# A hybrid attention block: the output gate on GpSimd, and half of the closing projection inside the unit loop

### What is the reference?

```python
o = jnp.einsum('bhqk,bhkd->bhqd', attn, v)          # 16 heads of 8
o = jnp.transpose(o, (0, 2, 1, 3)).reshape(B, T, C)
g_o = jax.nn.sigmoid(x @ W_go.T)
return o * g_o @ W_o.T
...
(x - m) / jnp.sqrt(v + eps)                         # layer norm of the sum
...
logits = tokens @ router_w.T
```

### Which lines change?

GpSimd multiplies each unit's outputs by the gates, 32 columns at a time, seven iterations after the unit's own. In iteration 62 TensorE transposes the first batch's 8 gated tiles and ScalarE copies them to XNT; in iteration 63 TensorE projects them; at the start of iteration 64 VectorE adds the residual and takes the statistics of groups 0 and 1. The two steps get two PSUM banks each from `spread_banks`. After the loop the norms of groups 0 and 1 come first, and only groups 2 and 3 are transposed, projected and added there. The reciprocal and normalization of all groups stay after the loop.

```diff
-LAG_BIAS, LAG_MAX, LAG_ROWS, LAG_PV, LAG_OUT = 1, 2, 3, 4, 5
+ROWS_STEP, RESID_STEP = NU - AHEAD, NU - AHEAD + 1
+LAG_BIAS, LAG_MAX, LAG_ROWS, LAG_PV, LAG_OUT, LAG_GATE = 1, 2, 3, 4, 5, 7
...
+            if r == 6 and j in (ROWS_STEP, RESID_STEP):
+                fills += [("rows" if j == ROWS_STEP else "resid", 0)]
...
# GpSimd
+            def gate(j):
+                pair, qt = UNITS[j]
+                b, hi = divmod(pair, IDX_HEADS)
+                cols = XN[:, b * QT + qt, HPI * HD * hi:HPI * HD * (hi + 1)]
+                pool.wait_ge(o_ready, j + 1)
+                pool.tensor_tensor(cols, OALL[:, pair, qt, :], cols, ALU.mult).then_inc(gated, 1)
...
+                if j >= LAG_GATE:
+                    gate(j - LAG_GATE)
+            for j in range(NU + LAG_MAX - LAG_GATE, NU):
+                gate(j)
...
# ScalarE
+                    if r == 6 and j == ROWS_STEP:
+                        for g in range(GROUPS // 2):
+                            act.wait_ge(rows_ready, g + 1)
+                            act.copy(XNT[:, 512 * g:512 * g + 512], PS[:, BANK_OF["rows", 0] + g, :]).then_inc(rows_taken, 1)
...
-            act.wait_ge(xn_ready, TILES * 4)
-            for g in range(GROUPS):
-                transposed(3, g)
-            for g in range(GROUPS):
-                deviations(3, g)
-                transposed(4, g)
+            act.wait_ge(gated, NU)
+            deviations(3, 0)
+            deviations(3, 1)
+            transposed(3, 2)
+            transposed(3, 3)
+            transposed(4, 0)
+            transposed(4, 1)
+            deviations(3, 2)
+            deviations(3, 3)
+            transposed(4, 2)
+            transposed(4, 3)
...
# TensorE
+            def first_rows():
+                emptied("rows", 0)
+                pe.wait_ge(gated, NU // BATCH)
+                for g in range(GROUPS // 2):
+                    for a in range(4):
+                        ins = pe.transpose(PS[:, BANK_OF["rows", 0] + g, P * a:P * a + P], XN[:, 4 * g + a, :], ident[:, :])
+                    ins.then_inc(rows_ready, 1)
+            def project_rows(bank, g):
+                for a in range(4):
+                    t = 4 * g + a
+                    ins = mm(PS[:, bank, P * a:P * a + P], XNT[:, P * t:P * t + P], wbT[:, 7, :])
+                return ins
+            def first_resid():
+                emptied("resid", 0)
+                for g in range(GROUPS // 2):
+                    pe.wait_ge(rows_taken, g + 1)
+                    project_rows(BANK_OF["resid", 0] + g, g).then_inc(resid_ready, 1)
...
+                    if r == 6 and j == ROWS_STEP:
+                        first_rows()
+                    if r == 6 and j == RESID_STEP:
+                        first_resid()
...
-            for g in range(GROUPS):
+            for g in range(GROUPS // 2, GROUPS):
                 transposes(3, g)
-            for g in range(GROUPS):
+            for g in range(GROUPS // 2, GROUPS):
                 after_act(("xT", 3, g))
                 k = bk.fill(pe, ("res", 1, g))
...
+                project_rows(k, g).then_inc(ps_ready, 1)
...
# VectorE
+                if j == NU:
+                    for g in range(GROUPS // 2):
+                        dve.wait_ge(resid_ready, g + 1)
+                        xs = X[:, 4 * g:4 * g + 4, :]
+                        dve.tensor_tensor(xs, PS[:, BANK_OF["resid", 0] + g, :].rearrange("p (a d) -> p a d", d=D), xs, ALU.add
+                                          ).then_inc(resid_taken, 1)
+                        dve.wait_ge(resid_taken, g + 1)
+                        statistics(3, g)
...
-            for t in range(TILES):
-                b, kb = t // QT, t % QT
-                dve.tensor_tensor(XN[:, t, :].rearrange("p (n c) -> p n c", n=IDX_HEADS),
-                                  OALL[:, b * IDX_HEADS:(b + 1) * IDX_HEADS, kb, :],
-                                  GO[:, t, :].rearrange("p (n c) -> p n c", n=IDX_HEADS), ALU.mult).then_inc(xn_ready, 1)
-            for g in range(GROUPS):
-                residual(1, g)
-                statistics(3, g)
-                if g:
-                    normalize(3, g - 1)
-            normalize(3, GROUPS - 1)
+            normalize(3, 0)
+            normalize(3, 1)
+            residual(1, 2)
+            statistics(3, 2)
+            residual(1, 3)
+            statistics(3, 3)
+            normalize(3, 2)
+            normalize(3, 3)
```

More of the change, by code:

```diff
@@ L116, in spread_banks @@
     for k, what in enumerate(fills):
-        n = 2 if what[0] == "logits" else 1
+        n = 2 if what[0] in ("logits", "rows", "resid") else 1
         b = min(range(5 - n), key=lambda b: max(since[b:b + n]))
@@ L350, in hybrid_block @@
             sem("st_ready"), sem("prob_ready"), sem("pv_step"), sem("ot_ready"), sem("ft_ready"), sem("fin_step"), sem("o_ready"))
+        gated, rows_ready, rows_taken = sem("gated"), sem("rows_ready"), sem("rows_taken")
+        resid_ready, resid_taken = sem("resid_ready"), sem("resid_taken")
         res_ready, out_stored = sem("res_ready"), sem("out_stored")
@@ L357, in plan_xt @@
                 bk.add(("xT", k, g), "act")
-        def plan_residual(k):
-            for g in range(GROUPS):
-                bk.add(("res", k, g), "dve")
         def plan_ffn(f):
@@ L446, in hybrid_block @@
         freed_before_units = {e: bk.count[e] for e in ("act", "dve")}
-        plan_xt(3)
-        plan_residual(1)
+        for g in range(GROUPS // 2, GROUPS):
+            bk.add(("xT", 3, g), "act")
+        for g in range(GROUPS // 2, GROUPS):
+            bk.add(("res", 1, g), "dve")
         plan_xt(4)
@@ L1170, in transposes @@
             def transposes(k, g):
-                pe.wait_ge(xn_ready, TILES * k + 4 * g + 4)
+                if k == 3:
+                    pe.wait_ge(gated, NU)
+                else:
+                    pe.wait_ge(xn_ready, TILES * (k if k < 3 else 3) + 4 * g + 4)
                 b = bk.fill(pe, ("xT", k, g))
@@ L1405, in emptied @@
                 for before, k in HELD_BY[kind, n]:
-                    pe.wait_ge({"first": mx_read, "step": gain_ready, "logits": expk_ready}[before], k + 1)
+                    if before in ("rows", "resid"):
+                        pe.wait_ge(rows_taken if before == "rows" else resid_taken, GROUPS // 2)
+                    else:
+                        pe.wait_ge({"first": mx_read, "step": gain_ready, "logits": expk_ready}[before], k + 1)
+            def first_rows():
[15 more added lines that the diff above has]
+                    project_rows(BANK_OF["resid", 0] + g, g).then_inc(resid_ready, 1)
             def indexer(j):
@@ L1528, in _ @@
             pe.wait_ge(o_ready, NU)
-            for g in range(GROUPS):
+            pe.wait_ge(rows_taken, GROUPS // 2)
+            pe.wait_ge(resid_taken, GROUPS // 2)
+            for g in range(GROUPS // 2, GROUPS):
                 transposes(3, g)
-            for g in range(GROUPS):
+            for g in range(GROUPS // 2, GROUPS):
                 after_act(("xT", 3, g))
                 k = bk.fill(pe, ("res", 1, g))
[L1535 to L1538, removed]
+                project_rows(k, g).then_inc(ps_ready, 1)
             ffn(1, 4, 0)
@@ L1825, in _ @@
             dve.wait_ge(o_ready, NU)
-            dve.wait_ge(sg_ready, 3 * TILES)
-            for t in range(TILES):
-                b, kb = t // QT, t % QT
-                dve.tensor_tensor(XN[:, t, :].rearrange("p (n c) -> p n c", n=IDX_HEADS),
-                                  OALL[:, b * IDX_HEADS:(b + 1) * IDX_HEADS, kb, :],
-                                  GO[:, t, :].rearrange("p (n c) -> p n c", n=IDX_HEADS), ALU.mult).then_inc(xn_ready, 1)
-            for g in range(GROUPS):
-                residual(1, g)
-                statistics(3, g)
-                if g:
-                    normalize(3, g - 1)
-            normalize(3, GROUPS - 1)
+            normalize(3, 0)
[6 more added lines that the diff above has]
+            normalize(3, 3)
             ffn(1)
```

### Where does the old version spend its time?

How to read it: one execution, slowest core, us unless ns; L and a number is a source line. 1 busy time by engine, 2 the same in 40 slices (tenths; PEclk the granted TensorE clock), 3 DMA queues, 4 the chain that set the end, 5 groups by cost and what they waited for, 6 DMA issues and landing times. The chain is left out here.

```text
span 856.6 us, 17730 instructions
## 1 busy us (share of the span) xinstructions
PE 655.2 (76%) x5739; PEld 370.7 (43%) x5818; DVE 647.3 (76%) x1936; ACT 483.9 (56%) x1020; POOL 445.9 (52%) x799
## 2 busy tenths in 40 slices
PE   5953497578988897897897897897897898631992
PEld 4752274233443443443443443443444454631671
DVE  4369131697999999999999999999999983684231
ACT  4347033267765776676676676676676675353231
POOL 4406575075888886554554455455455450025663
PEclk9975599699998999999999999999999999655897
DMA  8700511466000521400300400300300004101514
GB/s 265 312 1 29 144 48 38 121 210 109 2 2 1 118 92 57 79 2 2 79 2 2 80 2 2 71 10 2 75 6 2 2 1 153 46 10 49 142 36 119
DMA packets 48754, 54.06 MB, mean 63 GB/s; under 512 B 4996, under 2 KB 37812, under 8 KB 48404
## 3 DMA queue, kind: packets, MB, share of 16 engines
q1 hardware_dynamic: 45268, 46.37, 19.8%
q0 software_dynamic: 3392, 6.51, 2.4%
HBM read 27.52 MB, written 19.84 MB: 55 GB/s over the span
## 5 line engine op out<-in xcount | busy, mean ns | idle before, releaser
L1783 DVE MAX8 top<-W1s 128x8 f32<-128x1024 f32 (+7 forms) x256 | 194.4, 760 | 8.9
L1088 ACT ACTIVATE W2s<-PS 128x512 f32<-128x512 f32 x288 | 168.9, 595 | 51.3 <-PE PS L1150 48.5
L1785 DVE MATCH_REPLACE8 W1s<-top,W1s 128x1024 f32<-128x1024 f32 (+7 forms) x256 | 190.0, 742 | 0.0
L1150 PE MATMUL PS<-arena 128*128 128x256 bf16 (+7 forms) x896 | 182.1, 284 | 8.7 <-issue 4.3
L1798 DVE CUSTOM_DVE_ANT_0 larger<-PS,GAIN 128x512 bf16<-128x512 f32 (+7 forms) x256 | 108.6, 448 | 23.2 <-PE PS L1150 13.7
L1150 PE MATMUL PS<-W2s,VA 128*9 128x128 f32 x2304 | 111.3, 276 | 12.3 <-ACT W2s L1088 11.2
L1096 ACT ACTIVATE GAIN<-PS 128x512 f32<-128x512 f32 (+4 forms) x176 | 91.4, 519 | 35.3 <-DVE mx L1798 20.8
L1150 PEld LDWEIGHTS PS<-arena 128*128 128x128 bf16 (+1 forms) x896 | 86.2, 110 | 47.3 <-issue 3.5
L692 POOL DMA_INDIRECT BACK<-arena x74 | 70.3, 951 | 42.4 <-issue 19.3
L1150 PE MATMUL PS<-ident_b,BIAS 128*128 128x512 bf16 x210 | 81.1, 386 | 2.3 <-ACT W2s L1088 2.0
L811 POOL CAST mh<-mx 128x4 bf16<-128x4 f32 x64 | 12.9, 201 | 133.0 <-DVE mx L1798 132.7
(11 more groups left out here) (201 smaller groups left out, 1165.2 us busy)
## 6 DMA issues: line engine op xcount, KB each, us to landing
arena<-stacks SPq DMA_DIRECT2D x32, 192.0 KB
W1s<-in_L_ffn_W_dram SPq DMA_DIRECT2D x2, 2048.0 KB, 8.8
big<-big SPq DMA_DIRECT2D x32, 128.0 KB, 2.3
stacks<-arena SPq DMA_DIRECT2D x8, 384.0 KB, 2.8
XS<-arena SPq DMA_DIRECT2D x2, 1290.0 KB, 11.8
XNI<-BACK SPq DMA_DIRECT2D x8, 256.0 KB, 4.0
stacks<-arena SPq DMA_DIRECT2D x8, 256.0 KB, 3.1
arena<-XS SPq DMA_DIRECT2D x14, 129.0 KB, 2.7
```

The lines of the kernel that those rows point to most:

```text
L1088: act.activation(PROB[n % 4], PS[:, 4 + n % 2, :], ACT.Exp, scale=HD ** -0.5).then_inc(prob_ready, 1)
L1150: return pe.matmul(out_, lhsT, rhs, start=start, stop=stop, skip_group_check=True)
L1783: dve.max(top8[:, :], kv).then_inc(top_step, 1)
L1785: dve.match_replace(kv, top8[:, :], kv, TAKEN).then_inc(top_step, 1)
```

### What were the times without the change?

| | |
|---|---|
| median of 3 runs | 858.42 us (857.46 to 860.47) |
| the profiled execution | 858.43 us, span 856.6 us |
| busy share | PE 76%, DVE 76%, ACT 56%, POOL 52% |
| 210 to 300 us: PE, DVE, ACT, POOL busy | 76.94, 85.59, 58.75, 73.96 us of 90 |
| 500 to 600 us: PE, DVE, ACT, POOL busy | 83.78, 94.66, 66.79, 53.30 us of 100 |
| 714 to 724 us: PE, DVE, ACT, POOL busy | 7.92, 2.35, 6.36, 0.42 us of 10 |
| 736 to 745 us: PE, DVE, ACT, POOL busy | 5.68, 6.12, 1.72, 0.00 us of 9 |
| granted TensorE clock, 690 to 724, 724 to 736, 736 to 753 us | 1.00, 0.83, 0.50 |
| read of the router's logits by DVE | starts at 748.90 us |

### Did it help?

Change in run time: -0.79%.

The changed kernel takes 851.43 us (median of 6 runs, 850.38 to 853.62), beside 858.03 us for the kernel before (median of 6, 857.41 to 860.47). The ratio is 0.9921, with a 95% interval of 0.9907 to 0.9936: 5.5 to 8.0 us faster. The profiled execution of the changed kernel has a span of 850.0 us, that of before 856.6.

The account below looks back on a forecast made before the run. TensorE was taken to bound the loop's end, and engines waiting for one another the chain after it. With 9.8 us won in the chain and 3.5 lost in the loop, 6.3 us faster: 852.1 us, range 848.0 to 857.0.

Parts of the forecast that it names:

- 9.8 us won behind the loop: Chain after the last unit, from VectorE's gating to the last normalization: 10.9 us instead of 20.7, gain about 9.8 us.
- 3.5 us lost in it: End of the loop over units: TensorE's added 3.7 us exceed its 1.25 us to spare; 2.5 to 3.7 us come back.
- The gating products leave the chain, 3.33 us: After the loop: sixteen gating products, 3.33 us, go to GpSimd; only the last 32 columns remain, about 0.4 us.
- VectorE starts the first norm after gate, table load and roots, 1.98 us: Start of the chain after the loop: last gate 0.4 us, Sqrt table load 1.28, deviations 0.3, then batch one's normalizations.
- Two statistics and four norms follow without a wait, and all of it takes 10.9 us: After the loop: two normalizations 2.5 us, two residuals with statistics 2 x 1.93, two normalizations 2.5; batch two's projection ready in time.
- TensorE's 3.7 us come back in the loop as about 3.5, since it is the bound there: Loop's end, 690 to 714 us: TensorE gets half of 3.48 us transposes and 3.90 projection, with 1.25 us to spare.
- VectorE's 3.9 us for batch one fit into its idle time there: Loop's end: VectorE's 3.9 us for statistics fit its idle third, though ahead of the last two units' maxima.
- GpSimd's 64 products fall into its waits: In the loop: GpSimd's 64 gating products, about 0.3 us each, mostly fall into its waits.
- The forecast's worst case, 863.5 us: In the loop: GpSimd's products delay biases, 25 x 0.3 us, and statistics delay maxima 3.9; some 5 us slower; slower given 0.08.

### Why the prediction came out right, and where its steps were off

The change made the kernel 6.6 us faster (858.03 to 851.43 us; ratio 0.9921, interval 0.9907 to 0.9936). The forecast was 852.1 us, as 9.8 us won behind the loop less 3.5 us lost in it. Measured in the traces: 9.10 us won, from the last unit's output to the read of the router's logits, and 2.99 us lost, by which the last output moves away from that of unit 50, ahead of the moved work. Both terms were 0.5 to 0.7 us too large and have opposite signs; that the total came out so close is in part luck.

**The main cause** is that batch one's transposes, projection, residual and statistics left the chain that starts when the last unit's output is written. Up to the read of the router's logits that chain took 25.31 us before and 16.21 after. The change's two companions don't explain it: the gates alone on GpSimd, with batch one's work left where it was, shortened the chain by 0.57 us and left the time as it was (ratio 0.9994, interval 0.9978 to 1.0009). ScalarE's new order alone (the last square root ahead of a copy) shortened it by 0.97 us. With both taken off, some 7.6 of the 9.10 us are left for the moved work; that the three add up is argued, not shown. With the price of 2.99 us this makes 4.6 of the 6.6 us. Whole times leave the size less sure: ScalarE's order alone made the kernel 1.1 to 4.0 us faster (ratio 0.9970), more than the 0.97 us of its chain, and where the rest came from stays open. No run had the change with ScalarE's old order. The gates are still needed, since batch one can be transposed inside the loop only when its outputs are gated there.

**Forecast: The gating products leave the chain, 3.33 us.** They left, but the gain was not theirs. With the gates alone moved, VectorE idled 5.17 us in their place, waiting for the first projection. TensorE's transposes and ScalarE's copies had run beside the gating all along. The forecast's sum for the whole chain was not hurt, because it counted what is left there instead of adding up what was taken away.

**Forecast: VectorE starts the first norm after gate, table load and roots, 1.98 us.** Right in kind: it started 2.19 us after the last output's end. The table load took 1.28 us, as the Trainium skill, "ScalarE: Activation LUTs", section "What ACT_TABLE_LOAD costs", has it at about 1283 ns; the drain of about 1380 ns that the page adds is not seen here, since from the last gate's end at 726.92 us to the first root at 728.39 there are only 1.47 us in all; in the kernel before the load starts at 729.40, 0.02 us after the copy ahead of it ends.

**Forecast: Two statistics and four norms follow without a wait, and all of it takes 10.9 us.** It took 738.31 - 726.59 = 11.72 us. VectorE waited 0.17 us for the projection of batch two and 0.32 us for a root, and was later at the start by 0.21 us; the rest is small differences in the norms and sums. So the two waits, 0.49 us together, which the forecast had at nothing, are the larger part of the 0.8 us that it missed here. TensorE's projection of batch two took 3.78 us and not the 1.95 that half of the 3.90 us before makes, as the granted clock had fallen (0.55 on average from 728 to 732 us); it came 0.17 us too late for VectorE. Of these 0.8 us 0.1 came back behind the last norm (4.30 us to the logits instead of 4.42), so 9.10 of the 9.8 us were won.

**Forecast: TensorE's 3.7 us come back in the loop as about 3.5, since it is the bound there.** The mechanism was right, the term was too large: at full clock the 8 transposes take 1.07 us and the 8 projections 2.02, together 3.09, and the loop's end moved by 2.99. The forecast had halved two rows from behind the loop, 3.48 us of transposes and 3.90 us of projection. There the clock was lower in parts, 0.65 from 724 to 728 us, and the transposes followed VectorE's gating tile by tile: with the gating on GpSimd and a clock of 0.67 the same 16 transposes took 2.94 us. Doing this work twice added 2.66 us to TensorE and moved the loop's end by another 2.62. With the transposes 22 iterations earlier, where VectorE is busy 14.69 of 15 us, no output there came later, and the loop's price fell by 0.78 to 2.21 us.

**Forecast: VectorE's 3.9 us for batch one fit into its idle time there.** Right. With the 2.5 us of statistics taken out of the loop again, the loop's end did not move (price 3.01 against 2.99 us). The two residual sums, 1.4 us, were not moved out by themselves.

**Forecast: GpSimd's 64 products fall into its waits.** Right. They take 0.247 us each, and from the first unit to unit 57 the outputs kept their distance to the kernel before within 0.04 us, also from 260 to 300 us, where GpSimd is busy 33.74 of 40 us. The forecast's worst case, 863.5 us from delays of GpSimd and VectorE, needed two things that both did not happen.

### What carries over to other kernels?

Count what the chain looks like afterwards, engine by engine, and don't credit a change with the busy time it removes: 3.33 us of gating gone from VectorE alone gave 0.57 us, as another engine's work stood right behind it. Work moved from a tail into a pipelined loop costs the time of the engine that bounds the loop at that place, here about 1 to 1 for TensorE in the last units (2.66 us added, 2.62 us later) and nothing for VectorE's statistics and GpSimd's products; placed where another engine is the bound, it cost nothing here: 1.06 us of transposes left no step where VectorE was busy 14.69 of 15 us. Its inputs must be there by then. Take its duration from rows at the clock of the place it goes to.

### What did the runs show that I had not expected?

- Time won ahead of a half-clocked TensorE can vanish, by one trace of each kernel. With the square roots ahead of the last gate the last norm ended 1.22 us sooner, and the logits were read 0.13 us later after the last output than without: in the stretch from 736 to 740 us the granted clock was 0.50 instead of 0.83, and a group's logits took 1.72 us instead of 0.96. With the statistics behind the loop it was the other way round: 0.49 us lost at the last norm became 1.40 us at the logits, and there too a group's logits took 1.71 us. Two kernels that have the changed kernel's code from the last output on, but 0.92 and 0.93 as granted clock from 736 to 740 us, took 15.87 and 15.92 us for the chain instead of 16.21. How the stretch of full clock falls into this tail decides about a microsecond, as much as the edits themselves.
- Traces of programs that are the same up to the units are shifted against each other by up to 3.9 us at the first unit's output (238.46 us in one, 242.32 in another), and within a trace the loop then keeps its distances to a few hundredths of a microsecond over hundreds of microseconds, apart from single steps. Two of these, of 1.15 us each and far ahead of the moved work, have the granted clock beside them: at unit 38 it is 0.79 from 536 to 544 us in one trace, at unit 6 it is 0.79 from 276 to 284 us in another, where the kernel before has 1.00 both times, and at each VectorE waits 1.58 us for TensorE instead of 0.43. Three of my expectations had named absolute times of the last output; by these the kernel with TensorE's part twice (726.78 us) would have refuted the right theory. Read against unit 50 of its own trace it confirmed it, 5.61 us against 2.99.
- Eight fp32 transposes of 128x128 take 1.07 us and eight fp32 products of the same size 2.02, both at full clock.
